# A fused graph, mixer and expert kernel: maxima, evictions, counts and merged rows put in other places of a fixed order of work

### What is the reference?

```
xn = layernorm(x)                                   # x: 625 x 768 float32
# graph part: 3 layers, 4 heads of 192 each, edges = src, dst (20625) plus self loops
x1 = relu(xn @ W_ah + b_ah)
for W, a_s, a_d, b in layers:                       # 3 layers, all from x1
    h = (x1 @ W).reshape(N, 4, 192)
    e = leaky_relu(as_n[src] + ad_n[dst], 0.2)      # as_n = (h * a_s).sum, ad_n = (h * a_d).sum
    p = exp(e - segment_max(e, dst)[dst])
    out = segment_sum(p / segment_sum(p, dst)[dst] * h[src], dst);  xs.append(relu(out + b))
graph = relu(concat(xs) @ W_out + b_out)
# mixer part: q, k, v = xn @ w_qkv, 12 heads; per feature: q and k over their norms, then
y = v * k * k * q / (N + q * sum(k));  mixed = y @ w_proj + b_proj
x = x + graph + mixed
# transformer block on layernorm(x): attention (12 heads), global norm, best 2 of 8 experts, global norm
a = softmax(q @ k / sqrt(N)) @ v ...; merged rows = (w @ v).reshape(N, 768) @ W2 + b
```

### What was edited?

The list of steps and the places of side work change; no arithmetic does. The first count chunk comes one product later, and `trips` too. The maxima of heads 3 to 6 come after earlier `mix` steps, `mzT(0)` one `mix` step later, and the maxima of head 11 in two parts. At `gT` ScalarE reads the banks of the third transpose before its softmax part. GpSimd asks for rows in another order. `wT`, four of the `av` and the `mT` steps come at other places. New copies of softmax_parts run on VectorE too.

```
-    between = {... for half in range(2) for fo in range(KC) if half}
+    between = {... for half in range(2) for fo in range(KC) if half and fo}
...
-                (0, 3): lambda: (x_step("xnT", 4, where=[6, 7]), x_step("trips", ...), use_banks(0, 1, 2, 3, 6, 7))}
+                (0, 3): lambda: (x_step("xnT", 4, where=[6, 7]), use_banks(0, 1, 2, 3, 6, 7)),
+                (0, 4): lambda: x_step("trips", width=1, where=[4, 5])}
...
     x_step("asT", 1)
-    ft(3)
+    ft(4)
     x_step("mzT", 0)
-    ft(5)
+    ft(4)
     agg(0)
...
     f_step("v", 2)
+    x_step("wT")
     f_step("v", 3)
-    x_step("wT")
+    for hp in range(4):
+        x_step("av", hp)
     f_step("v", 4)
-    for hp in range(5):
-        x_step("av", hp)
     f_step("v", 5)
-    for t in range(3):
-        x_step("mT", t)
+    x_step("mT", 0)
+    x_step("av", 4)
+    x_step("mT", 1)
     x_step("av", 5)
-    h_steps("w2", {(0, 0): lambda: x_step("mT", 3), (0, 4): lambda: x_step("mT", 4)})
+    x_step("mT", 2)
+    h_steps("w2", {(0, 3): lambda: x_step("mT", 3), (0, 4): lambda: x_step("mT", 4)})
...
-             ("mix", 0, 1): ((2, 0, NT),), ("mix", 1, 0): ((3, 0, NT),), ("mix", 1, 2): ((4, 0, NT), (5, 0, NT)),
-             ("mix", 2, 2): ((6, 0, NT),), ...
-             ("agg", 5): ((10, 0, NT),), ("wo", 0, 1, 4): ((11, 0, NT),)}
+             ("mix", 0, 1): ((2, 0, NT), (3, 0, NT)), ("mix", 1, 1): ((4, 0, NT), (5, 0, NT)),
+             ("mix", 2, 0): ((6, 0, NT),), ...
+             ("agg", 5): ((10, 0, NT),), ("wo", 0, 1, 3): ((11, 0, 3),), ("wo", 0, 1, 4): ((11, 3, NT),)}
...
+HELD = {(4, 1), (5, 0)}
...
+    for i, s in enumerate(STEPS):                  # in softmax_schedule
+        if s[1] == "gT" and s[2][2] == 1:
+            ops[i], ops[i - 1] = ops[i - 1] + ops[i], ""
+            if STEPS[i - 2][2] in HELD:
+                ops[i], ops[i - 2] = ops[i - 2][-1] + ops[i], ops[i - 2][:-1]
...
             load_h(1)                              # GpSimd
-            mix_factors(0)
             pool.wait_ge(row_stored, 32)
             load_as_row(4)
-            store_y(0)
+            mix_factors(0)
             load_as_row(5)
             store_mz(0)
             load_rows(0)
             load_rows(1)
+            store_y(0)
+            load_as_row(6)
+            load_as_row(7)
             mix_factors(1)
             store_y(1)
-            load_as_row(6)
-            load_as_row(7)
...
                 elif name == "gT":                 # ScalarE
+                    if c == 2:
+                        softmax_parts(SOFT[si])
                     relu_parts(f1_hi[:, k, 0:N], tsp(b), bias_col[:, k0:k0 + 1], job)
-                    softmax_parts(SOFT[si])
+                    if c == 1:
+                        softmax_parts(SOFT[si])
+                        pump(pump_later)
...
                     k = 3 * pr + c                 # gT on VectorE; for c == 1 its parts ran ahead of the step before
                     relu_lo_part(f1_lo[:, k, 0:N], f1_hi[:, k, 0:N])
+                    if c == 1:
+                        softmax_parts(SOFT[si])
+                        pump(pump_later)
```

More of the change, by code:

```diff
@@ L144, in some_count @@
                 x_step("countT", *a)
-    between = {(half, fo): (lambda: some_count(1)) for half in range(2) for fo in range(KC) if half}
+    between = {(half, fo): (lambda: some_count(1)) for half in range(2) for fo in range(KC) if half and fo}
     def use_banks(*which):
@@ L152, in plan @@
                 (0, 1): lambda: (x_step("bounds", width=1, where=[4, 5]), x_step("xnT", 3, where=[2, 3])),
-                (0, 3): lambda: (x_step("xnT", 4, where=[6, 7]), x_step("trips", width=1, where=[4, 5]), use_banks(0, 1, 2, 3, 6, 7))}
+                (0, 3): lambda: (x_step("xnT", 4, where=[6, 7]), use_banks(0, 1, 2, 3, 6, 7)),
+                (0, 4): lambda: x_step("trips", width=1, where=[4, 5])}
     use_banks(0, 1, 4, 5)
@@ L279 @@
 MAX_AFTER = {("h", 2, 1, 0): ((0, 0, NT - 1),), ("h", 2, 1, 2): ((1, 0, NT - 1),), ("countT", NT - 1): ((0, NT - 1, NT), (1, NT - 1, NT)),
-             ("mix", 0, 1): ((2, 0, NT),), ("mix", 1, 0): ((3, 0, NT),), ("mix", 1, 2): ((4, 0, NT), (5, 0, NT)),
-             ("mix", 2, 2): ((6, 0, NT),), ("agg", 0): ((7, 0, NT),), ("wo", 0, 0, 1): ((8, 0, NT),), ("wo", 0, 0, 3): ((9, 0, NT),),
-             ("agg", 5): ((10, 0, NT),), ("wo", 0, 1, 4): ((11, 0, NT),)}
+             ("mix", 0, 1): ((2, 0, NT), (3, 0, NT)), ("mix", 1, 1): ((4, 0, NT), (5, 0, NT)),
+             ("mix", 2, 0): ((6, 0, NT),), ("agg", 0): ((7, 0, NT),), ("wo", 0, 0, 1): ((8, 0, NT),), ("wo", 0, 0, 3): ((9, 0, NT),),
+             ("agg", 5): ((10, 0, NT),), ("wo", 0, 1, 3): ((11, 0, 3),), ("wo", 0, 1, 4): ((11, 3, NT),)}
 MAXED = [(j, d) for s in STEPS for j, d0, d1 in MAX_AFTER.get((s[1], *s[2]), ()) for d in range(d0, d1)]
@@ L1364, in _ @@
             hs = 0
+            pump_later = -RING
             def softmax_parts(parts):
@@ L1395, in _ @@
             for si, (kind, name, args, n0, job) in enumerate(STEPS):
-                late = (name, *args) in (("mix", 4, 1), ("mix", 5, 0))
+                late = name == "mix" and args in HELD
                 if late:
-                    softmax_parts(SOFT[si][:-1])
+                    softmax_parts(SOFT[si])
+                    pump_later = pump_at(kind, name, args, n0)
                 elif si != FIRST_SOFT and name not in ("gT", "mzT"):
                     softmax_parts(SOFT[si])
-                if kind in "FTH" and not late:
+                if (name, *args) == ("ah", 2, 0):
+                    pump(5 - RING)
+                elif kind in "FTH" and not late and (name, *args) != ("ah", KC - 1, 1):
                     pump(pump_at(kind, name, args, n0))
@@ L1446, in _ @@
                     relu_parts(f1_hi[:, fo, 313 * half:313 * half + 313], ps[:, b + half:b + half + 313], bias_col[:, fo:fo + 1], job)
-                    if (fo, half) == (1, 0):
+                    if (fo, half) in ((2, 0), (KC - 1, 1)):
+                        pump(pump_at(kind, name, args, n0))
+                    if (fo, half) == (2, 0):
                         normalize(4, x_tm, x_tm)
@@ L1480, in _ @@
                         wait_freed(act, job)
-                        if late:
-                            softmax_parts(SOFT[si][-1:])
-                            pump(pump_at(kind, name, args, n0))
                         if args not in SQUARE_AT.values():
@@ L1699, in head_max @@
                                              ).then_inc(head_maxed, 1)
-                if h == GH - 1:
+                if h == GH - 1 and d1 == NT:
                     dve.wait_ge(head_maxed, NT * (j + 1))
@@ L1789, in zw_lo, with softmax_parts @@
                                          in1=f0_hi[:, fo, c].bitcast(F32), op0=ALU.mult, op1=ALU.subtract).then_inc(zw_split[half], 1)
-            hf, hs, first = [0], 0, []
+            def softmax_parts(parts):
+                for part in parts:
+                    if part in "as":
+                        softmax_start()
+                    if part in "fs":
+                        softmax_finish()
+            hf, hs, first, pump_later = [0], 0, [], -RING
             def x_tile(t):
@@ L1803, in _ @@
             for si, (kind, name, args, n0, job) in enumerate(STEPS):
[L1804 to L1809, removed]
+                if (name, *args[2:]) != ("gT", 1):
+                    softmax_parts(SOFT[si])
+                if name == "mix" and args in HELD:
+                    pump_later = pump_at(kind, name, args, n0)
+                elif kind in "FTH" and (name, *args) != ("ah", KC - 1, 1):
                     pump(pump_at(kind, name, args, n0))
@@ L1848, in _ @@
                         trips = dve.value_load(trips_i[0:1, 0:1], min_val=1, max_val=UNITS)
-                    if c == CHUNKS - 2:
+                    if c == (CHUNKS - 2 if j else CHUNKS - 1):
                         with dve.Fori(0, trips) as q:
@@ L1858, in _ @@
                     n = CHUNKS * j + c + LOOK
-                    if n < CHUNKS * NT and (j, c) != (0, CHUNKS - 1):
+                    if n < CHUNKS * NT and n != CHUNKS:
                         make_chunk(n)
@@ L1891, in _ @@
                     elif (fo, half) == (KC - 1, 1):
+                        make_chunk(CHUNKS)
                         pump(pump_at(kind, name, args, n0))
-                        make_chunk(CHUNKS - 1 + LOOK)
                 elif name == "gT":
```

### What did one profiled run look like?

How to read it: one execution, slowest core, us unless ns; L and a number is a source line. 1 busy time by engine, 2 the same in 40 slices (tenths; PEclk the granted TensorE clock), 3 DMA queues, 4 the chain that set the end, 5 groups by cost and what they waited for, 6 DMA issues and landing times.

```text
span 1219.3 us, 20280 instructions
## 1 busy us (share of the span) xinstructions
PE 1175.7 (96%) x7875; PEld 1146.5 (94%) x7875; DVE 737.5 (60%) x1490; ACT 554.1 (45%) x866; POOL 159.4 (13%) x236
## 2 busy tenths in 40 slices
PE   8999998989989999999998999999999999999997
PEld 7888897989989999999997999999999999999996
DVE  6889975877876656575333677424652375236743
ACT  5755533467646555132123267315741475137510
POOL 3022334332112102023001010100000000000000
PEclk9999999999999999999999999999999999999998
DMA  6434547355334415613224353222222222222211
GB/s 161 118 90 118 155 114 201 124 138 117 82 103 116 105 56 189 164 40 96 65 73 150 88 153 87 79 79 66 78 67 77 78 78 78 79 77 67 73 33 64
DMA packets 142983, 121.08 MB, mean 99 GB/s; under 512 B 12270, under 2 KB 133484, under 8 KB 142893
## 3 DMA queue, kind: packets, MB, share of 16 engines
q1 hardware_dynamic: 126108, 79.60, 23.3%
q0 software_dynamic: 15568, 37.94, 11.9%
q10 hardware_dynamic: 1216, 2.29, 0.5%
HBM read 106.74 MB, written 12.93 MB: 98 GB/s over the span
## 4 chain that ended last, share of the span: by engine, by line
PE 86%; DVE 6%; ACT 2%; issue 2%; DMA 2%; POOL 1%; SPq 0%; DVEq 0%; ACTq 0%; POOLq 0%
PE ps L959 52%; PE ps L970 22%; PE ps L1062 7%; DVE junk L1697 2%; PE ps L1105 1%; PE ps L982 1%; DMA o_scr<-o_fm 1%; DVE w_lo L1612 1%; PE ps L1163 1%; DVE stats L1629 0%; DVE prob L1670 0%; DMA h_scr<-h_st 0%; ACT relu_t L1354 0%; DVE f_lo L1713 0%; DMA x_tm<-in_x_dram 0%
## 5 line engine op out<-in xcount | busy, mean ns | idle before, releaser
L959 PE MATMUL ps<-f_hi,w_hi 128*128 128x314 f32 x1008 | 244.9, 313 | 3.2 <-DVE w_lo L1612 1.5
L959 PE MATMUL ps<-f_hi,w_lo 128*128 128x314 f32 x1008 | 241.3, 309 | 0.0
L959 PE MATMUL ps<-f_lo,w_hi 128*128 128x314 f32 x1008 | 241.2, 309 | 0.0
L1612 DVE TENSOR_TENSOR w_lo<-w_raw,w_hi 128x768 fp32r<-128x768 f32 x185 | 176.0, 976 | 47.9 <-ACT w_hi L1308 47.3
L970 PE MATMUL ps<-w_hi,f_hi 128*125 128x384 f32 x540 | 185.6, 344 | 2.3 <-issue 2.2
L970 PE MATMUL ps<-w_lo,f_hi 128*125 128x384 f32 x540 | 182.3, 338 | 0.0
L970 PE MATMUL ps<-w_hi,f_lo 128*125 128x384 f32 x540 | 182.2, 337 | 0.0
L959 PEld LDWEIGHTS ps<-f_hi,w_hi 128*128 128x128 f32 x1008 | 173.9, 191 | 6.2 <-issue 3.2
L959 PEld LDWEIGHTS ps<-f_lo,w_hi 128*128 128x128 f32 x1008 | 173.7, 191 | 0.0
L959 PEld LDWEIGHTS ps<-f_hi,w_lo 128*128 128x128 f32 x1008 | 172.9, 190 | 0.0
L1557 ACT ACTIVATE w_hi<-w_raw 128x768 fp32r<-128x768 f32 x90 | 73.5, 838 | 164.8 <-PE ps L959 164.8
(11 more groups left out here) (275 smaller groups left out, 1559.8 us busy)
## 6 DMA issues: line engine op xcount, KB each, us to landing
w_raw<-in_L_ffn_proj_w_dram SPq DMA_DIRECT2D x48, 384.0 KB, 3.4
w_raw<-in_L_ffn_fc_w_dram SPq DMA_DIRECT2D x47, 384.0 KB, 3.6
w_raw<-in_L_ffn_W_w_dram SPq DMA_DIRECT2D x24, 384.0 KB, 3.6
rows<-mz_scr POOLq DMA_DIRECT2D x24, 312.5 KB, 5.1
w_raw<-in_L_gnn_W_dram SPq DMA_DIRECT2D x18, 384.0 KB, 4.2
w_raw<-in_L_mix_w_qkv_dram SPq DMA_DIRECT2D x18, 384.0 KB, 6.0
w_raw<-in_L_gnn_W_out_dram SPq DMA_DIRECT2D x18, 384.0 KB, 4.4
h_scr<-h_st POOLq DMA_DIRECT2D x30, 188.5 KB, 5.4
```

What stands on the lines that cost most here:

```text
L959: ins = pe.matmul(ps[:, b + o:b + o + HT], w, x[:, k, c0:c0 + HT], start=(k == 0 and i == 0), stop=(k == nk - 1 and i == 2))
L1612: return dve.tensor_tensor(w_lo[:, n_slot, :], w_raw[:, n_raw, :], w_hi[:, n_slot, :].bitcast(F32), ALU.subtract)
```

### What were the times without the change?

| | before |
|---|---|
| time, median of 3 | 1221.64 us |
| profiled execution, its own time | 1221.12 us |
| span of the profile | 1219.3 us |
| PE busy (matmul) | 1175.7 us, 96% |
| DVE busy | 737.5 us, 60% |
| ACT busy | 554.1 us, 45% |
| POOL busy | 159.4 us, 13% |
| PE ps L982 (transposes) after waiting for DVE mz L1707 | 7.9 us in 2 waits |

### Did it help?

Run time went down by 0.58%.

The changed kernel takes 1214.25 us (median of 4 runs, 1214.1 to 1215.54) against 1221.93 us for the kernel before: ratio 0.9942, 95% interval 0.9924 to 0.9959. That is 7.7 us faster where 17 us were forecast. A second timing on another chip gave 1213.78 us against 1223.39 us, ratio 0.9914 (0.9898 to 0.9929); one of its five runs was a slow one, 2028.06 us at a granted clock of 0.71, and stays out of the ratio.

What follows compares the result with a forecast made beforehand. TensorE, busy nearly throughout, was taken to set the end, with near 29 us of waits and clock to win. Terms summed to -22 us, +5 came back: net -17 us, predicted 1205 us, range 1198 to 1213.

Steps and rivals of the forecast that it cites:

- the sum of what comes back: Softmax parts pushed later on ScalarE and VectorE return as waits of TensorE at agg, the head sums: an estimated +5 us.
- First transpose of maxima: At the first mzT, moved one 5 us product back: its 4.9 us wait and its clock should vanish, -6 us.
- Maxima of heads 4 to 6 into an idle stretch: Maxima move partly to where VectorE is less busy; TensorE reaches the first agg earlier too: -3 of 4.5 us.
- Banks read ahead of softmax parts: At gT, ScalarE reads banks ahead of softmax parts of about 1.4 us each: -4 us.
- Second transpose of maxima: At the second mzT, two of five maxima are kept behind the last product: -3 us.
- Merged rows loaded in time: Merged rows get a whole product more between store and load; the 4.3 us wait and a clock dip go: -5 us.
- Counts one product later: Count chunks, taken one product later, bring up to -1 us.
- The clock term: Three pauses at granted clock 0.83 over 10 us cost 1.7 us each beyond their wait, two others about 1.5: some 8 us.
- The strongest way to the other side: Postponed softmax parts and weight splits delay every early agg and several products 1 to 3 us: 1226 us; slower 0.03.

### Why the direction was right and the size was wrong

The change was forecast at 1205 us (1198 to 1213), 17 us faster; it took 1214.25 us, 7.7 us faster than the 1221.93 us before. The cause of the gain is the one forecast: TensorE no longer waits for VectorE's masked maxima. In the trace before it waited 4.9 and 3.0 us at the two transposes of maxima and 2.8 us at the second sum of a head; with the maxima, the first transpose and GpSimd's order put back alone these waits returned (5.0, 3.0 and 2.8 us) and the kernel took 1219.2 us (ratio to before 0.9975, 0.9956 to 0.9994), where the whole change had 0.9942 (0.9924 to 0.9959) and 0.9914 (0.9898 to 0.9929) in two timings. From the first mixer product to the end of the seventh head sum that trace took 191.3 us, against 186.2 us in the changed kernel, which is 5.0 us of the gain. The step that failed is the sum of what comes back: put at 5 us, with no row behind it, and at softmax parts only. By the lists of TensorE's waits 19.8 us of waiting went and 14.1 us came elsewhere, at softmax tiles (3.2 us more), low parts of operands (3.7), the first count loop (3.2), a bank that ScalarE empties late (1.6) and others. The second step that failed is the clock, put at 8 us: TensorE's busy time fell by 1.5 us.

- **First transpose of maxima, forecast at -6 us.** Its wait of 4.9 us did go, with its stretch at a granted clock of 0.83. But the stage it lies in, from the first mixer product to the first head sum, fell only from 56.00 to 53.73 us. GpSimd's calls had been reordered with the maxima: the store of the first mixed row stood behind four loads, its low part landed 9.0 us after its issue, VectorE lost 2.7 us at that buffer and ScalarE behind it, and TensorE waited 2.0 us at a bank. With this store ahead of the loads the wait was gone and the stage took 49.90 us, so the 6 us were there to be had; part of them went on into the next wait.
- **Maxima of heads 4 to 6 into an idle stretch, -3 us.** From the first head sum to the end of the second the time fell 1.91 us (31.96 to 30.05). The 2.8 us wait at the second sum went, but the first sum, which had waited for nothing, now waits 2.5 us: it comes earlier, the mixed row is late, and VectorE takes five maxima of head 6 (3.7 us) in front of its softmax tiles. No run moved head 6 alone, so how the 2.5 us divide is open.
- **Banks read ahead of softmax parts, -4 us.** Undone alone: 1216.02 us, ratio 0.9947 (0.993 to 0.9965), where the whole change had 0.9942 and 0.9914; that is 0.6 or 4.0 us, and the stages give 2.5 us, or 4.1 us where TensorE's clock was full at the ninth head sum. So it is not shown that this term was mis-sized. Reading the banks of a pair's first two transposes first took three waits of about 2 us from the third and put 1.9 us (1.0 us of it in no wait that the profile names) and 2.1 us at the fifth and ninth head sums, whose softmax tiles now come behind the pair rows. ScalarE and VectorE do the same work in either order, and both orders have something that TensorE needs at the end.
- **Second transpose of maxima, -3 us.** It came: -3.86 us in its stage, shared between the split of head 11's maxima and the bank order, each of which lost 2 to 3 us there when undone.
- **Merged rows loaded in time, -5 us.** The 4.3 us wait went and the stage fell 2.43 us, since TensorE then waited 2.6 us for the low part of the third merged row, behind two evictions and DMA issues of ScalarE. With the old order put back alone, this stage took 79.95 us against 79.46 us: by that trace the part is worth 0.5 us. The same order had taken 81.89 us in the kernel before, where stores of attention outputs landed later and TensorE waited 4.3 us for the rows instead of 2.2; why they did is open.
- **Counts one product later, up to -1 us.** Nothing: waits of 5.5 us without it, 5.8 us with it, and the stage 163.8 us against 164.4 us, in traces from one chip (162.95 us in the changed kernel's first trace).
- **The clock term.** The forecast took 1.7 us for a pause that shows a granted clock of 0.83 over 10 us, and 8 us in all. The size of one such pause was right (1.67 us, below). Such stretches did go at 200, 250 and 360 us, but came at 220 and 390 us, the one at 650 us kept its 0.83, and TensorE's busy time fell only by 1.5 us (1175.7 to 1174.2) of the 7.0 us of the span; its idle time fell by 5.5 us (43.6 to 38.1).

The strongest way to the other side, late softmax parts that make every early sum wait, was seen in kind (five waits of 6.4 us in all for softmax tiles instead of three of 3.2) and too large in size.

### What carries over to other kernels?

Before a removed wait is booked as gain, follow the engine that released it to its next task, and the one that needs the bank or buffer after that: a step moved forward on an in-order engine moves another back. Look at what a small store stands behind when a buffer hangs on it. Judge a reordered kernel by a ledger of stages (the time between the same two matmuls in either trace), from more than one trace of each kernel, since one stage of the same code came out 3.6 us apart here. Undo each part alone before its share is believed.

### What did the runs show of the hardware that was not expected?

The same wait cost more in one trace than in another. At the ninth head sum TensorE waited 2.1 us in the changed kernel and 2.1 us in the same kernel with its counts taken one product earlier. This is the stretch from 390 to 400 us in the two, the changed kernel first:

```profile
390.00:400.00 10.00, 9.43 (x47) 9.43 (x48) 7.03 (x11) 6.89 (x13) 1.39 (x3) 0.83 0.58 153
390.00:400.00 10.00, 9.43 (x56) 9.43 (x57) 7.03 (x11) 8.57 (x17) 2.78 (x3) 1.00 0.56 149
```

The busy time of TensorE is 9.43 us in both, but it holds 47 matmul records in one and 56 in the other, at a clock of 0.83 and 1.00, which means that part of the first stretch ran at 1.2 GHz instead of 2.4. From the first to the last matmul record of that sum it is 12.42 us against 10.75: 1.67 us by the clock alone. Of the seven traces that keep the changed order of banks and softmax parts there, four took 12.42 us and three 10.74 or 10.75 us.

The same holds at the start. Six traces are of kernels that are alike up to the first mixer product. From the first product to there they took 162.95 us with no stretch of low clock, 164.42, 164.46 and 164.48 us with one (from 60 to 70 us, beside the wait of 3 us for the first count loop), and 166.24 and 166.55 us with two (from 30 to 40 us as well). The Trainium skill, "TensorE: Matmul & The Clock Gate", Part 1, has the array at one of two clocks by how busy it has been lately, and calls the number of slow matmuls at the start of a kernel variable from run to run; these traces agree that there are two levels and that their shares vary, and show it in mid kernel, with 1.67 us for one and the same pause. So a pause cannot be priced with its clock as a fixed sum, and a difference of 1 to 2 us between two variants may be nothing else.

The landing time of one store differed by what else was in flight. The low part of the first mixed row, 313 KB, landed 9.0 us after its issue when it stood behind the loads of rows, 5.5 us when it was issued ahead of them, and 5.2 us in the kernel before, by the lists of DMA issues in this order (count, KB, us to landing):

```profile
y_scr<-y_lo POOLq DMA_DIRECT2D x1, 313.0 KB, 9.0
y_scr<-y_lo POOLq DMA_DIRECT2D x1, 313.0 KB, 5.5
y_scr<-y_lo POOLq DMA_DIRECT2D x1, 313.0 KB, 5.2
```

The Trainium skill, "DMA: Bandwidth & Descriptors", section "Issuing engines are not separate DMA queues", has the transfers of all issuing engines interleave on the same 16 DMA engines; the 9.0 us, with six loads by GpSimd and one by SyncE in flight, agree.
